# Two-layer residual kernel with per-sequence weights: the second token set's first LoRA layer with tokens on partitions, and h taken through DRAM

**Trace summary.** One profiled execution on the slowest core, in us unless ns is written; L12 is line 12 of the kernel. 1 busy time (PEld: TensorE's weight loads), 2 busy tenths in 40 slices (PEclk: granted clock), 3 DMA queues, 4 the chain that ended last, 5 costly groups with the idle time before them and its releaser, 6 DMA issues.

```text
span 114.8 us, 1982 instructions
## 1 busy us (share of the span) xinstructions
PE 110.7 (96%) x591; PEld 97.8 (85%) x591; DVE 63.5 (55%) x148; ACT 49.8 (43%) x106; POOL 22.9 (20%) x75
## 2 busy tenths in 40 slices
PE   6999999999999999999999999999999999999990
PEld 6899888888888889999999888888888889999980
DVE  3687974596497757559594344342242343425531
ACT  4193585654866572435453272422342242333220
POOL 5685000170000042250632007000000000020240
PEclk9999999999999999999999999999999999999999
DMA  3989994896134442003235234100000000001102
GB/s 81 344 269 289 291 230 63 202 319 177 51 72 87 120 105 65 0 0 80 57 98 125 58 91 126 57 0 0 0 6 0 0 0 0 0 0 46 49 6 91
DMA packets 17932, 10.48 MB, mean 91 GB/s; under 512 B 9986, under 2 KB 17282, under 8 KB 17922
## 3 DMA queue, kind: packets, MB, share of 16 engines
q1 hardware_dynamic: 17634, 10.10, 33.1%
q10 hardware_dynamic: 288, 0.26, 0.7%
HBM read 8.26 MB, written 2.10 MB: 90 GB/s over the span
## 4 chain that ended last, share of the span: by engine, by line
PE 54%; issue 34%; POOL 3%; DVE 3%; POOLq 1%; DVEq 1%; ACT 1%
PE y_ps L672 4%; PE y_ps L671 4%; PE y_ps L670 4%; PE gate_ps L616 4%; PE gate_ps L618 4%; PE gate_ps L622 4%; PE up_ps L616 4%; PE up_ps L622 4%; PE up_ps L618 4%; POOL out_sb L383 3%; PE gate_ps L557 2%; PE up_ps L632 1%; PE up_ps L631 1%; PE gate_ps L632 1%; PE gate_ps L631 1%
## 5 line engine op out<-in xcount | busy, mean ns | idle before, releaser
L851 DVE TENSOR_TENSOR sg<-up_ps,sg 128x512 f32<-128x512 f32 x16 | 11.1, 692 | 25.7 <-PE up_ps L633 21.8
L461 ACT ACTIVATE hT_hi<-sg 128x512 fp32r<-128x512 f32 x16 | 10.1, 631 | 22.8 <-DVE sg L851 22.8
L670 PE MATMUL y_ps<-wdx,hT_hi 128*128 128x320 f32 (+1 forms) x64 | 19.8, 309 | 0.0
L671 PE MATMUL y_ps<-wdx,hT_hi 128*128 128x320 f32 (+1 forms) x64 | 19.7, 307 | 0.0
L672 PE MATMUL y_ps<-wdx,hT_lo 128*128 128x320 f32 (+1 forms) x64 | 19.7, 308 | 0.0
L373 POOL COPY ad_grp<-ad_raw 128x128 f32 x32 | 9.6, 343 | 45.1 <-DVE wdx L837 33.1
L455 ACT ACTIVATE sg<-gate_ps 128x512 f32<-128x512 f32 x16 | 9.6, 599 | 10.1 <-PE gate_ps L633 7.8
L855 DVE TENSOR_TENSOR hT_lo<-sg,hT_hi 128x512 fp32r<-128x512 f32 x16 | 10.9, 681 | 4.9 <-ACT hT_hi L461 4.9
L383 POOL TENSOR_TENSOR out_sb<-out_sb,x_tok 128x256 f32<-128x256 f32 x7 | 5.2, 740 | 41.0 <-ACT out_sb L473 41.0
L671 PEld LDWEIGHTS y_ps<-wdx,hT_hi 128*128 128x128 f32 x64 | 12.1, 188 | 0.1
L670 PEld LDWEIGHTS y_ps<-wdx,hT_hi 128*128 128x128 f32 x64 | 12.0, 188 | 0.1
(11 more groups left out here) (133 smaller groups left out, 204.8 us busy)
## 6 DMA issues: line engine op xcount, KB each, us to landing
w_raw<-in_Wg SPq DMA_DIRECT2D x4, 256.0 KB, 5.0
w_raw<-in_Wu SPq DMA_DIRECT2D x4, 256.0 KB, 5.4
b_raw<-in_B_all SPq DMA_DIRECT2D x8, 128.0 KB, 4.5
w_raw<-in_Wd SPq DMA_DIRECT2D x2, 512.0 KB, 5.9
bd_raw<-in_B_all SPq DMA_DIRECT2D x32, 32.0 KB, 1.7
out_dram<-x_blk SPq DMA_DIRECT2D x32, 32.0 KB, 1.6
x_tok<-out_dram SPq DMA_DIRECT2D x8, 128.0 KB, 2.2
out_dram<-out_sb SPq DMA_DIRECT2D x8, 128.0 KB, 1.7
```

What stands on the lines that cost most here:

```text
L461: act.activation(hT_hi[:, j % KK], sg[:, j % 2], ACT.Copy).then_inc(hT_hi_ready, 1)
L670: pe.matmul(ps, hT_hi[:, t, group(g)], hi, start=(start and t == ts[0]), stop=False, skip_group_check=True)
L671: pe.matmul(ps, hT_hi[:, t, group(g)], lo, start=False, stop=False, skip_group_check=True)
L851: dve.tensor_tensor(sg[:, j % 2], up_ps[j % 2][:], sg[:, j % 2], ALU.mult).then_inc(h_ready, 1)
```

**Starting point.**

- time before, median of 3 runs: 117.22 us (117.18 to 117.67)
- the profiled execution: time, span of the trace: 116.56 us, 114.8 us
- PE busy: 110.7 us, 96%
- DVE, ACT, POOL busy: 63.5 us (55%), 49.8 us (43%), 22.9 us (20%)
- granted TensorE clock, mean: 0.998
- moved by DMA: 10.48 MB
- PE busy in 40 to 65 us, in 65 to 95 us: 25.0 us, 30.0 us
- DVE busy in the same stretches: 16.4 us, 10.6 us
- ACT busy in the same stretches: 10.6 us, 10.4 us

**Computes.**

```python
x = x + einsum('bct,bcd->bdt', x, w0[idx])             # layer 0: 32x32 mix of a sequence's tokens
def lora(x, W, A, B): return x @ W + (x @ A[idx]) @ B[idx]   # rank R = 16
h = silu(lora(x, Wg, Ag, Bg)) * lora(x, Wu, Au, Bu)    # 256 -> 1024
x = x + lora(h, Wd, Ad, Bd)                            # 1024 -> 256
```

**Change tried.** Set 1's first layer swaps its operands: the tokens of one group (128) are stationary and 512 hidden features move, so each group has two parts, and h comes out with tokens on partitions. B's rows are then those of the group's own four sequences, gathered on ScalarE's DMA queue (four transfers a group) into the layout with hi rows and rest rows one above the other, in the order of the tiles; two products in place of three take the ranks in. The ranks are placed by `rx_place` and turned by VectorE. To come to the second layer, each part of h is turned in 32x32 blocks by VectorE, written to `out` (used as scratch) in one transfer and read back in four; the last part is turned by TensorE instead. The order on TensorE becomes: `down(0)`, layer 0 of groups 4 to 7, then for each group of set 1 one `down` of group 1, 2, 3, 4 and the group's two parts, then `down` of 5, 6 and 7.

```diff
+    Q = 2
+    QT = KK // Q
+    PARTS = Q * (G - GU)
+    AHEAD = {GU: 1, GU + 1: 2, GU + 2: 3, GU + 3: 4}
...
-        x1T_banks = [y_ps[0], y_ps[1], spare_ps, side_ps] + [gate_ps[g % 2] for g in range(GU, G)]
+        x1T_banks = [y_ps[0], y_ps[1], spare_ps, side_ps] + [gate_ps[0], gate_ps[1], up_ps[0], up_ps[1]]
         def x1T_ps(g):
             return x1T_banks[g][:, 0:D].rearrange("p (k t) -> p k t", k=K)
         idx_ps = up_ps[1][:, 0:S]
+        b_rows = b_raw[:].rearrange("p c m i -> p (c m i)")
+        b_grp = [b_hi, b_lo]
+        h_back = x1_blk[:].rearrange("p g b j k -> p (g b j k)").rearrange("p (i t n) -> p i t n", i=2, t=QT)
+        def h_blk(i):
+            return xt[:, i % 2].rearrange("p m t -> p (m t)")
+        def h_rows(i):
+            z = i % 2 if i < PARTS - 2 else 1
+            return out.rearrange("(z s) c d -> z (s c d)", z=G // 2)[GU // 2 + z].rearrange(
+                "(p e) -> p e", p=P)
+        def part_cols(q):
+            return slice(q * QT, (q + 1) * QT)
+        def xa_ps(g):
+            return (spare_ps, side_ps)[g % 2][:, 0:2 * P]
+        hT_last_ps = spare_ps[:].rearrange("p (t n) -> p t n", t=QT)
...
+            def write_h(i):
+                sp.wait_ge(h_blk_ready, i + 1)
+                if i >= 2:
+                    sp.wait_ge(h_in[i - 2 if i < PARTS - 2 else i - 1], 16 * SG)
+                sp.dma_start(h_rows(i), h_blk(i)).then_inc(h_out[i], 16)
+            def read_h(i):
+                sp.wait_ge(h_out[i], 16)
+                if i >= 2:
+                    sp.wait_ge(hT_lo_ready, KK + i - 1)
+                for b in range(SG):
+                    sp.dma_start(h_back[b * C:(b + 1) * C, i % 2].rearrange("p t (a j) -> p t a j", a=SG),
+                                 h_rows(i).rearrange("(a i) (t b j) -> b i t a j", a=SG, t=QT, b=SG)[b]
+                                 ).then_inc(h_in[i], 16)
...
             def store(g):
+                if g >= GU:
+                    last = PARTS - 4 if g < GU + 2 else PARTS - 2
+                    sp.wait_ge(h_in[last], 16 * SG)
...
-            for g in range(GU):
-                gather_bd(g + GU)
-                store(g)
-                for n in L0_AFTER.get(g - 1, ()):
-                    read_x1(n)
-                for n in L0_AFTER.get(g, ()):
-                    write_x1(n)
+            gather_bd(GU)
+            gather_bd(GU + 1)
+            write_x1(GU)
+            write_x1(GU + 1)
+            store(0)
+            read_x1(GU)
+            write_x1(GU + 2)
+            read_x1(GU + 1)
+            write_x1(GU + 3)
+            read_x1(GU + 2)
+            read_x1(GU + 3)
+            gather_bd(GU + 2)
             for g in range(GU, G):
+                sp.wait_ge(x1_tok_in[g], 16)
+            for g in range(GU, G):
+                i = Q * (g - GU)
+                write_h(i)
+                store(AHEAD[g])
+                if g == GU:
+                    gather_bd(G - 1)
+                read_h(i)
+                if i + 1 < PARTS - 1:
+                    write_h(i + 1)
+                    read_h(i + 1)
+            for g in range(GU + 1, G):
                 store(g)
...
+            def rx_hi(g):
+                act.wait_ge(rxT_ready, g - GU + 1)
+                act.activation(xt_hi[:, :, group(g)], rxT[:], ACT.Copy).then_inc(rx_hi_ready, 1)
+            def gather_b(g):
+                if g == GU:
+                    act.wait_ge(b_lo_ready, KK)
+                else:
+                    act.wait_ge(b_grp_ready, 2 * (g - GU))
+                for s, n in enumerate(adapters(ENG.Activation, g)):
+                    act.dma_start(b_rows[s * C:(s + 1) * C],
+                                  B_all[bass.ds(n, 1), :, 0:2 * I].rearrange("a r i -> (a r) i")).then_inc(b_grp_in, 16)
+            def b_round_group(g):
+                act.wait_ge(b_grp_in, 16 * SG * (g - GU + 1))
+                if g < GU + 2:
                     act.wait_ge(gate_done, KK)
                     act.wait_ge(up_done, KK)
-                act.activation(xt_hi[:, m].rearrange("p (h t) -> p h t", h=2), xt[:, :, m], ACT.Copy
-                               ).then_inc(xt_hi_ready, 1)
+                else:
+                    act.wait_ge(up_done, KK + Q * (g - GU - 1))
+                for m in range(2):
+                    act.activation(b_grp[g % 2][:, m].rearrange("p (c t) n -> p c t n", t=T),
+                                   b_rows[:, m * I:(m + 1) * I].rearrange("p (c n t) -> p c t n", c=NC, t=T),
+                                   ACT.Copy, scale=sign_lo[:]).then_inc(b_grp_hi_ready, 1)
...
-                if j >= 2:
+                if j >= KK + 2:
+                    act.wait_ge(h_blk_ready, j - KK - 1)
+                elif j >= 2:
                     act.wait_ge(hT_lo_ready, j - 1)
                 act.activation(sg[:, j % 2], gate_ps[j % 2][:], ACT.Silu).then_inc(silu_ready, 1)
             def hidden_hi(j):
                 act.wait_ge(h_ready, j + 1)
-                if j >= KK:
-                    act.wait_ge(down_done, GU)
-                act.activation(hT_hi[:, j % KK], sg[:, j % 2], ACT.Copy).then_inc(hT_hi_ready, 1)
+                act.activation(hT_hi[:, j], sg[:, j % 2], ACT.Copy).then_inc(hT_hi_ready, 1)
+            def back_hi(i):
+                g = GU + i // Q
+                act.wait_ge(down_done, g - GU + 1)
+                if i < PARTS - 1:
+                    act.wait_ge(h_in[i], 16 * SG)
+                    ps = h_back[:, i % 2]
+                else:
+                    act.wait_ge(h_turned, 1)
+                    ps = hT_last_ps
+                act.activation(hT_hi[:, part_cols(i % Q), group(g)], ps, ACT.Copy).then_inc(hT_hi_ready, 1)
...
+                if j == KK - 2:
+                    gather_b(GU)
+            b_round_group(GU)
+            rank_hi(0)
+            for g in range(GU, G):
+                x1_hi(g)
+            gather_b(GU + 1)
+            ad_round(2)
+            final(0)
+            bd_round(2)
+            rx_hi(GU)
+            for g in range(GU, G):
+                d, i = AHEAD[g], Q * (g - GU)
+                rank_hi(d)
                 if g + 1 < G:
-                    ad_round(g + 1)
-                rank_hi(g - 1)
-                if g - 1 == RANKS_AFTER:
-                    ranks_hi_of_set1(0)
-                    ranks_hi_of_set1(1)
-                final(g - 1)
+                    b_round_group(g + 1)
+                silu(KK + i)
+                ad_round(d + 2)
+                final(d)
+                bd_round(d + 2)
+                if g + 2 < G:
+                    gather_b(g + 2)
+                silu(KK + i + 1)
+                if g > GU:
+                    back_hi(i - 2)
+                    back_hi(i - 1)
                 if g + 1 < G:
-                    bd_round(g + 1)
-            for g in range(1, GU):
-                second_layer(g)
-            rank_hi(GU - 1)
-            final(GU - 1)
-            for j in range(KK, J):
-                silu(j)
-                if j == KK:
-                    ad_round(GU + 1)
-                    bd_round(GU + 1)
-                hidden_hi(j)
-            for g in range(GU + 1, G):
-                second_layer(g)
+                    rx_hi(g + 1)
+            d = AHEAD[G - 1] + 1
+            rank_hi(d)
+            ad_round(d + 2)
+            back_hi(PARTS - 2)
+            back_hi(PARTS - 1)
+            final(d)
+            bd_round(d + 2)
+            rank_hi(d + 1)
+            final(d + 1)
...
-            def rank_in_of_set1():
-                ps = (spare_ps, side_ps)
-                pe.wait_ge(x1_blk_ready, GU)
-                pe.wait_ge(x1_hi_ready, G)
-                pe.wait_ge(x1_lo_ready, G)
-                for m in range(2):
-                    for k in range(K):
-                        a, rest = (a_[:, m, k].rearrange("p r n -> p (r n)") for a_ in (a_hi, a_lo))
-                        pe.matmul(ps[m][:], a, xs_hi[:, k], start=(k == 0), stop=False)
-                        pe.matmul(ps[m][:], a, xs_lo[:, k], start=False, stop=False)
-                        mm = pe.matmul(ps[m][:], rest, xs_hi[:, k], start=False, stop=(k == K - 1))
-                    mm.then_inc(xt_done, 1)
+            def rank_in_own(g):
+                if g >= GU + 2:
+                    pe.wait_ge(rx_ready, g - GU - 1)
+                else:
+                    pe.wait_ge(x1_blk_ready, GU)
+                pe.wait_ge(x1_hi_ready, g + 1)
+                pe.wait_ge(x1_lo_ready, g + 1)
+                ps = xa_ps(g).rearrange("p (m r n) -> p m r n", m=2, n=N)
+                for k in range(K):
+                    pe.matmul(ps, xs_hi[:, k, group(g)], a_hi[:, :, k], start=(k == 0), stop=False)
+                    pe.matmul(ps, xs_hi[:, k, group(g)], a_lo[:, :, k], start=False, stop=False)
+                    mm = pe.matmul(ps, xs_lo[:, k, group(g)], a_hi[:, :, k], start=False, stop=(k == K - 1))
+                mm.then_inc(xa_done, 1)
...
```

(278 more changed lines are left out.)

3 lines of the change are left out of this document (removed).

**Effect.** The edit cost 15.3% of the run time.

The changed kernel takes 134.9 us (median, 134.66 to 135.62), before 117.2 us: a ratio of 1.153 (95% interval 1.149 to 1.157). It is 17.7 us slower. The profiled execution took 135.1 us with a span of 133.2 us.

A forecast was written before the change was run, and what follows sets the result against it. The prediction took TensorE to bound the kernel. From 117.2 us it took off 3.1 for saved matmuls and added 4 for the wait ahead of set 1 and 1 for later waits: 119.1 us, range 115.6 to 122.0.

The forecast's parts named there:

- h going to DRAM and back should hide behind a group's work: Second-layer input of set 1: its write to DRAM and read back should cost no time; no number given.
- The wait ahead of set 1: TensorE waits for all four x1_turn before set 1's first tile, behind VectorE and ScalarE work: 2.5 to 5 us, likeliest 4.
- The DMA issues on ScalarE's queue: Four gather issues on ScalarE ahead of x1_turn, taken to span 2.04 us like those of a like gather.
- The gain of 3.1 us on TensorE: Set 1's adapter ranks take 32 matmuls, not 48, saving 3.7 us; four transposes add about 0.6.
- VectorE has about 11 us of work per group: Later groups: VectorE's 11 us against TensorE's 11.7, with ScalarE's DMA issues in its chain; perhaps 1 us of waits in all.
- The way to the other side in the prediction: Cheap DMA issues and early B rows shrink the first wait to about 1.5 us: 115.6 us; faster by over 0.5%: 0.27.

**Why the prediction was wrong.**

The prediction named a slower kernel, but 119.1 us (115.6 to 122.0) where 134.9 us was measured: 1.9 us of an effect of 17.7.

**The main cause.** The second layer's input h of set 1 goes through DRAM, and it comes back so late that TensorE stands 9.7 us on the adapter product of group 3 (`rank_out(3)`): ScalarE waits in order for h and only then rounds what that product needs. Without the writes and reads of h the ratio to the kernel before falls from 1.153 to 1.061, some 10.8 of the 17.7 us; this takes the traffic of the trip off the queues too. The first part is turned at 68.5 us, but SyncE, which takes its transfers in order, writes it at 78.7, behind 16 writes and 4 reads of the layer-0 result, the wait for them, and a gather. Without that layer-0 trip it is written at once, TensorE's wait is 2.35 us and the kernel takes 126.6 us (one run; a run of the kernel before beside it took 118.6). The gathers of B rows on the other queue lengthen the same path: with one gather in place of four the first write comes 6.5 us after its turn in place of 10.2, the wait is 3.3 us and the time 127.2 us (one run beside the same one of before). So the late return of h is shown, with two causes of its lateness that overlap; how the 17.7 us divide between them beyond these runs isn't settled, as their gains don't add up.

**"h going to DRAM and back should hide behind a group's work": this step failed.** It had no number. The trip, write, wait, four reads, took 10.2 us for part 0 (78.66 to 88.90), and 7.0 us for the last part of the kernel with least in its way, against 11.8 us for a whole group of TensorE, in which two such trips follow each other in one queue. And part 0 had waited 10.2 us for its write. The list of SyncE's transfers ahead of the first was in the diff; at the 0.43 us that one issue takes, 16 of them alone are 7 us by estimate. The prediction followed TensorE, VectorE and ScalarE in order, and not SyncE.

**The wait ahead of set 1, predicted 2.5 to 5 us and likeliest 4: the mechanism was right, the place and the size partly.** TensorE had gaps of 3.7 and 1.7 us, 5.4 together, and 1.4 us more by a lower clock. The larger one was not on the turns, but earlier, on `rank_out(0)`, which stands behind the rests of B on VectorE. The turns ended 16.8 us after the last tile of set 0 (43.86 to 60.67), where about 14 was predicted. The B rows came later than assumed: a group's gather is 1 MB, and the first had ScalarE wait until 9.1 us after its first issue. With this gather issued one tile earlier, the first wait vanished and the kernel took 131.0 us (one run).

**The DMA issues on ScalarE's queue, taken as 2.04 us, fit:** 1.82 us for the first four, though 2.80 for the third gather.

**The gain of 3.1 us on TensorE fits.** Before, the tiles of set 1 begin and `down` of group 4 begins at:

```profile
62.54 0.63 PE L616 MATMUL gate_ps<-xs_hi,w_hi 128*128 128x512 f32 x2
...
95.47 0.30 PE L670 MATMUL y_ps<-wdx,hT_hi 128*128 128x320 f32 x1
```

So the tiles run from 62.5 to 95.5 us and not from 65 to 97; less 0.24 for a `rank_out` between them they took 32.7 us. Set 1's parts take 4 × 7.3 after. Less the four transposes (0.36 us, predicted 0.6) and 0.1 more for the rank-in, 3.0 us are gained. TensorE saves this and stands 15.7 us, five times as long.

**"VectorE has about 11 us of work per group", with 1 us of waits from it: the work was about right, and not what cost time.** A rest of 512 elements took 0.75 us, within the 0.7 to 1.1 assumed, and a rounding of 1024 elements 1.22 (mean of four), within the "at most 1.26". From the `rank_out` of one group to that of the next VectorE was busy 10.3 us (75.84 to 97.70) and 10.4 us (97.70 to 112.39). With h's trip left out and all this work kept, TensorE has no wait over 2.4 us.

**The clock was not in the sum.** TensorE's granted clock was 0.50, which is 1.2 GHz, over 97.7 to 103.4 us, after it had stood for 9.7 us; 512-column matmuls then started 0.43 us apart in place of 0.23. With the one after the first stand this cost 4.3 us. In the changed kernel each of the two gaps over 3 us is followed by the low clock, and those of 0.5 and 1.7 us are not. A shorter one can be enough: with one gather in place of four, a gap of 2.0 us ahead of 54.07 us is followed by 0.50 from 55 us on. The page "TensorE: Matmul & The Clock Gate" of the Trainium skill, section "What's actually happening", says that a clock gate passes only a part of the pulses, set by how busy TensorE has been recently. The traces agree with that in the falls named here.

**The way to the other side in the prediction,** a first wait of only 1.5 us and 115.6 us in all, assumed that the rest hides. Even with the layer-0 trip and three gathers left out and the first gather earlier, the kernel took 120.3 us (mean of the two faster runs) against 117.2. In that run's profile TensorE's gaps were 1.45, 1.07 and 2.56 us, which is more than it had saved.

What stays open: 0.7 us of the 18.4 by which the last matmul starts later, and whether another order of SyncE's queue would bring h back in time with all work kept, which wasn't tried. Taking the returned parts up one group later on ScalarE and VectorE (145.3 us, one run) shows only that a later place for the wait isn't enough.

**To carry to other kernels.**

When a change sends data through DRAM, write down for each issuing engine what stands ahead of the new transfers, with the issue time of each (here 0.43 us) and every wait between them: an idle engine with a full queue is as late as a busy one. Give the round trip a number from the nearest rows and set it against the moment at which the first in-order engine asks for it, not against the work of the busiest engine. And a kernel in which TensorE never stands has a hidden reserve, the clock: a stand of a few us can cost once more behind it.

**What the runs showed of the hardware.**

A gather under way on ScalarE's queue made transfers of SyncE's queue land later. The last four small writes of the layer-0 result, 32 KB each, took 5.2 us from issue to landing (median) beside a gather of B rows. With the first gather one tile earlier they took 6.1, again beside a gather, and with the later gathers left out 1.8. The 256 KB write of part 1 took 4.3 us with a gather under way, 2.38 of them its own issue, and 4.4 (2.40) in the kernel with the earlier first gather; with the later gathers left out it took 2.5 (0.63). The Trainium skill, "DMA: Bandwidth & Descriptors", section "Issuing engines are not separate DMA queues", says that transfers started by different engines run on the same 16 DMA engines and interleave, and that several issuers save only the time to initiate. The traces agree on the sharing. On the initiating they show that this time can matter: issuing the four reads of a part took 2.6 to 2.9 us on SyncE, as much as they took to land (median 2.7).

Issuing at the same time did not by itself slow the two queues. In the changed kernel one issue on each was held until 69.37 us, for 1.61 and 1.37 us where 0.43 and 0.32 are usual, so four writes took 3.11 and four gather transfers 2.80. With the first gather one tile earlier, four writes (from 63.31 us) and four gather transfers (from 62.97) were issued side by side in 1.86 and 1.76, as fast as apart. What held the two isn't shown.
